# A rearranged opening: spare parts of q and k written whole and early, loads on two queues, text sum on VectorE

**Profiler page.** How to read it: one execution, slowest core, us unless ns; L and a number is a source line. 1 busy time by engine, 2 the same in 40 slices (tenths; PEclk the granted TensorE clock), 3 DMA queues, 4 the chain that set the end, 5 groups by cost and what they waited for, 6 DMA issues and landing times.

```text
span 1147.4 us, 17683 instructions
## 1 busy us (share of the span) xinstructions
PE 956.6 (83%) x5720; PEld 448.8 (39%) x5720; DVE 751.4 (65%) x1733; ACT 667.8 (58%) x1244; POOL 519.8 (45%) x537
## 2 busy tenths in 40 slices
PE   0620689999999999999999999999999999989754
PEld 0520334344444444443444444443444444434232
DVE  5210178568956786688766885679577866766724
ACT  4220277766765666766675677567666666666510
POOL 2689463325606751486227640756058514330230
PEclk9999899999998999999999999999999998999955
DMA  2200220220022201120123002300112011200000
GB/s 39 35 4 0 65 63 1 63 54 13 1 48 47 56 0 45 27 75 1 27 42 77 2 0 57 75 17 0 46 34 68 0 46 27 69 1 1 16 7 22
DMA packets 52794, 36.41 MB, mean 32 GB/s; under 512 B 39980, under 2 KB 48665, under 8 KB 52761
## 3 DMA queue, kind: packets, MB, share of 16 engines
q1 hardware_dynamic: 47864, 32.95, 12.1%
q0 software_dynamic: 4896, 3.05, 1.8%
HBM read 9.65 MB, written 4.97 MB: 13 GB/s over the span
## 4 chain that ended last, share of the span: by engine, by line
PE 51%; DVE 20%; issue 12%; POOL 10%; ACT 5%; SPq 1%; DMA 0%; DVEq 0%; POOLq 0%; ACTq 0%
PE slot L1457 20%; DVE negmax L1019 11%; PE o_acc L1471 10%; PE slot L1355 7%; PE slot L1348 7%; ACT e_flat L819 3%; POOL rows_flat L545 3%; DVE less L1075 2%; PE slot L1506 2%; PE slot L1444 2%; PE slot L1342 2%; DVE st_p L955 1%; POOL q L531 1%; POOL q L533 1%; DVE x2T L990 1%
## 5 line engine op out<-in xcount | busy, mean ns | idle before, releaser
L1019 DVE TENSOR_REDUCE negmax<-slot 123x1 f32<-123x861 f32 x448 | 464.5, 1049 | 232.6 <-PE slot L1459 226.6
L819 ACT ACTIVATE e_flat<-slot,negmax 123x861 f32<-123x861 f32 x448 | 436.7, 976 | 309.4 <-DVE negmax L1019 301.6
L1457 PE MATMUL slot<-k,q 64*123 64x430 f32 x896 | 422.1, 571 | 37.9 <-ACT e_flat L819 29.8
L1459 PE MATMUL slot<-k,q 64*123 64x431 f32 x896 | 422.9, 572 | 0.0
L1457 PEld LDWEIGHTS slot<-k,q 64*123 64x123 f32 x896 | 136.7, 184 | 233.0 <-issue 109.8
L1471 PE MATMUL o_acc<-e_flat,vs 123*32 123x349 f32 (+1 forms) x1792 | 188.2, 537 | 3.1 <-DVE vs L1036 2.3
L545 POOL DMA_INDIRECT rows_flat<-in_L_txt_tables,ids_now x153 | 151.6, 991 | 66.4 <-issue 63.0
L1459 PEld LDWEIGHTS slot<-k,q 64*123 64x123 f32 x896 | 136.8, 184 | 0.0
L615 POOL PARTITION_ALL_REDUCE edge<-edge x8 | 3.0, 377 | 233.4 <-issue 233.4
L1471 PEld LDWEIGHTS o_acc<-e_flat,vs 123*32 123x32 f32 x1792 | 47.7, 110 | 141.2 <-issue 133.8
L819 ACT ACTIVATION_READ_ACCUMULATOR e_flat<-slot,negmax 123x1 f32 x448 | 86.7, 193 | 0.0
(11 more groups left out here) (214 smaller groups left out, 1283.8 us busy)
## 6 DMA issues: line engine op xcount, KB each, us to landing
q<-qn SPq DMA_DIRECT2D x128, 107.6 KB
patches<-in_x SPq DMA_DIRECT2D x120, 49.0 KB
k<-kn SPq DMA_DIRECT2D x64, 53.9 KB
k<-kn SPq DMA_DIRECT2D x64, 53.8 KB
out<-o_c SPq DMA_DIRECT2D x16, 196.0 KB
rows_flat<-in_L_txt_tables,ids_now POOLq DMA_INDIRECT x153
out<-o_c SPq DMA_DIRECT2D x8, 215.2 KB
e_flat<-in_L_attn_W_qkv SPq DMA_DIRECT2D x1, 192.0 KB
```

The costliest lines, as they stand in the source:

```text
L819: j.drain(act.activation(e[:, s % 2, h, :, :], j.tile[0:P, FIRST:FIRST + NU].rearrange("p (t q) -> p t q", t=T), ACT.Exp, bias=negmax[:, s ...
L1019: dve.tensor_reduce(out=negmax[:, s % 2, h:h + 1], in_=j.tile[0:P, FIRST:FIRST + NU], axis=AX.X, op=ALU.max, negate=True).then_inc(negmax_ ...
L1457: pe.matmul(j.tile[0:P, FIRST:BANK], q2[g][0:HALF, h, cols], k2[g][0:HALF, h, 0:KA], start=True, stop=True)
L1459: j.fill(pe.matmul(j.tile[0:P, BANK:BANK + KB], q2[g][HALF:128, h, cols], k2[g][HALF:128, h, :], start=True, stop=True))
```

**Timings so far.**

| What, in the profiled execution | us |
|---|---|
| TensorE busy, whole span | 956.6 (83%) |
| VectorE busy, whole span | 751.4 (65%) |
| ScalarE busy, whole span | 667.8 (58%) |
| GpSimd busy, whole span | 519.8 (45%) |
| 12 patch loads of batch 0 issued on SyncE's queue | 1.27 to 11.74 |
| VectorE waits for patches in the middle of its hashing | 4.90 |
| GpSimd's constants done | 16.2 |
| ScalarE fills constant rows, then normalizes patches | 16.1 to 23.7, then 3.2 |
| ids of batch 0 ready; first gather starts | 33.2; 34.24 |
| silu product, token matmuls, eviction of batch 0 | 64.40 for 0.97; 65.42 for 2.87; 68.33 for 0.54 |
| GpSimd's sum of the 18 rows, start to end | 65.24 to 69.35 |
| Batch 1's patches: norm on ScalarE; transposes; embedding | 71.97 for 3.17; 75.29 for 2.82; 127.66 for 2.88 |
| q of batch 0: projection starts; loads that spread q start | 121.23; 125.39 |
| GpSimd busy from 80 to 110; the other engines | 29.2; 0 |

**Task.**

```python
def reference(x, x_txt, ...):
    # image: 8x8 patches of (3, 224, 224) -> 784 patches of 192 values
    tokens = layernorm(patches, ln1_g, ln1_b) @ W1 + b1
    tokens = layernorm(tokens, ln2_g, ln2_b)
    tokens = jnp.concatenate([tokens, tokens, tokens], axis=1)       # every image token three times
    h = silu(layernorm(tokens @ Wp1 + bp1, lnp_g, lnp_b)) @ Wp2 + bp2
    # text: 77 bytes, 18 rolling hashes (n = 3..20), one table row for each
    text = sum(tables[t][ids_t] for t in range(18)) / 19
    h = jnp.concatenate([h, text], axis=1)                           # (8, 3*784 + 77, 64)
    u = layernorm_plain(h)
    n = layernorm(u, ln_gamma, ln_beta)
    q, k, v = split(n @ W_qkv.T)                                     # 8 heads of 32
    attn = softmax(q @ k.T * 32 ** -0.5)
    out = einsum('bhij,bhid->bhjd', attn, v) * sigmoid(u @ W_gate.T + b_gate)
    h = h + u + out @ W_final.T + b_final
    w = layernorm_plain(h)
    return h + w + scatter(top_half(w @ wr + br), ffn(w))            # top 1214 of 2429 tokens
```

**Modification.**

- The spare parts: the whole of q2 is set to one in one memset for each half of the heads, and the whole of k2 to log 3 / 32 (0 for text keys) by copies of 64 rows each; the loads of q and k then overwrite their 32 rows. So 32 products of 1 and log 3 / 32 replace one of 1 and log 3. This is done right after the scales of batch 0's patches, ahead of the gathers. SyncE instead of TensorE waits for it.
- Fills: zeros and a new tile of ones are GpSimd's first memsets with a semaphore of their own, so that ScalarE's filling of rows need not wait for all constants; the first affine select follows, and the weights' spare rows are set late, with their own semaphore.
- Loads: half of batch 0's patch loads and W1 and Wp1 are issued from ScalarE's queue.
- The sum of batch 0's text rows is one reduction on VectorE, between the centering of y and the silu product.
- Batch 1's patch statistics, scales, norm, transposes and evictions stand behind those of u and n of batch 0 (on TensorE and ScalarE behind v).
- The spreading of q and k has a semaphore for each head, and loads are in an order by heads. In the prologue the gathers are split 4, 6, 8 instead of 8, 8, 2, and A5 goes ahead of W1 and W2.

```diff
-LOG3 = float(np.log(3.0))
+SPARE = D - DH
+LOG3 = float(np.log(3.0)) / SPARE
...
-    "prologue": ["W5", "W6", "P1", "P2", "W7", "P3", "A4", "W1", "W2", "A5", "W3", "W4", "A6", "A7",
-                 "A1", "A2", "A8", "A9", "q0", "k0", "v0", "A3"],
+    "prologue": ["W5", "W6", "P1", "P2", "W7", "P3", "A4", "A5", "W1", "W2", "W3", "W4", "A6", "A7",
+                 "A8", "A9", "q0", "k0", "v0", "A1", "A2", "A3"],
...
             load(tok_raw[:, :], x_txt, text_in)
-            load_patches(0)
+            load_patches(0, range(QW // 2))
...
-            sp.wait_ge(consts_ready, 1)
+            sp.wait_ge(weight_rows_ready, 1)
...
             def spread_quad(body, c, g):
 
+                def queries(h):
+                    for r in range(2):
+                        load(q2[g][HALF * r:HALF * r + DH, h, :], qn[DH * h:DH * h + DH, :], spread[g][h])
+
+                def keys(h):
+                    load(k2[g][0:DH, h, 0:KA], kn[DH * h:DH * h + DH, 0:KA], spread[g][h])
+                    load(k2[g][HALF:HALF + DH, h, :], kn[DH * h:DH * h + DH, KA:NU], spread[g][h])
+
                 Job(body, f"q{g}", c).wait_drained(sp)
-                for h in range(HQ):
-                    for r in range(2):
-                        load(q2[g][HALF * r:HALF * r + DH, h, :], qn[DH * h:DH * h + DH, :], spread[g])
+                queries(0)
+                queries(1)
                 Job(body, f"k{g}", c).wait_drained(sp)
                 for h in range(HQ):
-                    load(k2[g][0:DH, h, 0:KA], kn[DH * h:DH * h + DH, 0:KA], spread[g])
-                    load(k2[g][HALF:HALF + DH, h, :], kn[DH * h:DH * h + DH, KA:NU], spread[g])
+                    keys(h)
+                    if h + 2 < HQ:
+                        queries(h + 2)
...
                         place_text(0)
+                        sp.wait_ge(spare_rows_ready, 1)
                         spread_quad("prologue", 0, 0)
...
+            step(pool.memset(zeros7[:, :], 0.0))
+            pool.memset(ones[:, :], 1.0).then_inc(fill_ready, 1)
...
-            for tile in (wp1, wp2, wqkv, wgate, wroute, wh):
-                step(pool.memset(tile[D:KP, :], 0.0))
             step(pool.memset(ident[:, :], 0.0))
+            step(pool.affine_select(out=ident[:, :], in_=ident[:, :], compare_op=ALU.not_equal, fill=1.0,
+                                     base=0, pattern=[[-1, 128]], channel_multiplier=1))
...
+            for tile in (wp1, wp2, wqkv, wgate, wroute, wh):
+                step(pool.memset(tile[D:KP, :], 0.0))
+            pool.sem_inc(weight_rows_ready)
...
                 for g in range(2):
-                    for a in (DH, HALF + DH):
-                        step(pool.memset(q2[g][a:a + DH, :, :], 0.0))
-                        step(pool.memset(k2[g][a:a + DH, :, :], 0.0))
-                        step(pool.memset(q2[g][a:a + 1, :, :], 1.0))
-                    step(pool.tensor_copy(k2[g][DH:DH + 1, :, 0:KA],
-                                          log_copies[DH:DH + 1, 0:KA].unsqueeze(1).to_broadcast([1, HQ, KA])))
-                    step(pool.tensor_copy(k2[g][HALF + DH:HALF + DH + 1, :, :],
-                                          log_copies[HALF + DH:HALF + DH + 1, KA:NU].unsqueeze(1).to_broadcast([1, HQ, KB])))
+                    step(pool.memset(q2[g][:, :, :], 1.0))
+                    step(pool.tensor_copy(k2[g][0:HALF, :, 0:KA],
+                                          log_copies[0:HALF, 0:KA].unsqueeze(1).to_broadcast([HALF, HQ, KA])))
+                    step(pool.tensor_copy(k2[g][HALF:128, :, :],
+                                          log_copies[HALF:128, KA:NU].unsqueeze(1).to_broadcast([HALF, HQ, KB])))
...
             def prologue():
                 patch_scales(0)
-                gather(0, range(0, 8))
+                spare_rows()
+                gather(0, range(0, 4))
                 finish_norm("x", 0, x2, PI, x_normed)
-                gather(0, range(8, NS - 2))
+                gather(0, range(4, 10))
                 finish_norm("y", 0, y2, PI, y_normed)
-                gather(0, range(NS - 2, NS))
-                sum_text(0)
-                patch_scales(1)
-                spare_rows()
+                gather(0, range(10, NS))
                 finish_norm("u", 0, u, P, u_ready)
                 finish_norm("n", 0, n2, P, n_ready)
+                patch_scales(1)
                 make_hub(0)
                 gather(1, range(0, NS // 2))
...
-                act.wait_ge(consts_ready, 1)
+                act.wait_ge(fill_ready, 1)
...
+            def issue_loads():
+
+                for q in range(QW // 2, QW):
+                    for c in range(C):
+                        act.dma_start(patches[q:PI:QW, c, :, :],
+                                      x[0, c].rearrange("(r y) (q w) -> q r y w", y=PS, q=QW)[q]).then_inc(patches_in, 16)
...
             def prologue():
+                issue_loads()
                 fill_rows()
...
+            def sum_text():
+
+                dve.wait_ge(rows_in, 16 * NS)
+                chain(dve.tensor_reduce(out=text[:, :], in_=rows.rearrange("p n d -> p d n"), axis=AX.X, op=ALU.add))
+                chain.sync()
+                dve.tensor_scalar(text[:, :], text[:, :], 1.0 / (NS + 1), None, ALU.mult).then_inc(text_ready, 1)
...
                 embedded_center("y", 0)
-                patch_stats(1, range(T))
-                moments("p", 1, PI)
+                sum_text()
                 silu_product(0)
                 u_stats("prologue", 0, 0)
                 u_center(0)
                 n_stats(0)
                 n_center(0)
+                patch_stats(1, range(T))
+                moments("p", 1, PI)
                 pick_ids(1)
...
                 if t == 0:
-                    pe.wait_ge(spread[g], SPREAD * (b + 1))
+                    pe.wait_ge(spread[g][h], SPREAD * (b + 1))
...
-                patch_transposes("prologue", ("A1", "A2"), 0, 1)
                 u_transposes("prologue", 0, 0)
                 n_transposes("prologue", 0, 0)
                 Job("prologue", "W4", 0).wait_drained(pe)
                 query_key("prologue", 0, "q", 0)
                 query_key("prologue", 0, "k", 0)
                 values("prologue", 0, 0)
+                patch_transposes("prologue", ("A1", "A2"), 0, 1)
                 embed("prologue", ("A2", "A3"), 0)
-                pe.wait_ge(spare_rows_ready, 1)
```

More of the change, by code:

```diff
@@ L140, in build @@
         zeros7 = sb("zeros7", [128, T])
+        ones = sb("ones", [128, 1])
         ln1_gb = sb("ln1_gb", [FC, 2, 2])
@@ L247, in build @@
         text_in = sem("text_in")
+        fill_ready = sem("fill_ready")
+        weight_rows_ready = sem("weight_rows_ready")
         consts_ready = sem("consts_ready")
@@ L268, in build @@
         hub_ready = sem("hub_ready")
-        spread = [sem(f"quad{g}_spread") for g in range(2)]
+        spread = [[sem(f"quad{g}_head{h}_spread") for h in range(HQ)] for g in range(2)]
         spare_rows_ready = sem("spare_rows_ready")
@@ L295, in wait @@
                 eng.wait_ge(s, value)
-        SPREAD = 16 * 4 * HQ
+        SPREAD = 16 * 4
         HALF = 64
@@ L373, in build @@
         patch_tile = lambda t: patches[:, :, :, PS * t:PS * t + PS].rearrange("p c y x -> p (c y) x")
-        NTW, NW = 19, 15
+        NTW_SP, NTW_ACT, NW = 14, 5, 15
+        NTW = NTW_SP + NTW_ACT
         block = ctx.enter_context(nc.Block())
@@ L381, in load, with load_patches @@
                 sp.dma_start(dst, src, allow_slow_non_contiguous=elements).then_inc(s, 16)
-            def load_patches(b):
-                for q in range(QW):
+            def load_patches(b, columns=range(QW)):
+                for q in columns:
                     for c in range(C):
@@ L399, in _ @@
             column = lambda a: a.rearrange("(n a) -> n a", a=1)
-            w1_d = p["L0_tok_W1"].rearrange("(f c) n -> c f n", c=C)
-            for src, dst in ((w1_d, lambda a, b_, k: w1_raw[a:b_, k, :]),
-                             (p["L0_tok_ln1_g"].rearrange("(f c o) -> c f o", c=C, o=1), lambda a, b_, k: ln1_gb[a:b_, k, 0:1]),
+            for src, dst in ((p["L0_tok_ln1_g"].rearrange("(f c o) -> c f o", c=C, o=1), lambda a, b_, k: ln1_gb[a:b_, k, 0:1]),
                              (p["L0_tok_ln1_b"].rearrange("(f c o) -> c f o", c=C, o=1), lambda a, b_, k: ln1_gb[a:b_, k, 1:2])):
                 half = PS * PS // 2
[L406 to L411, removed]
+                load_w(dst(0, 2 * half, 0), src[0], True, 0)
+                load_w(dst(2 * half, 3 * half, 0), src[1, 0:half], True, 0)
+                load_w(dst(0, half, 1), src[1, half:2 * half], True, 0)
+                load_w(dst(half, 3 * half, 1), src[2], True, 0)
             for n, name in enumerate(("L0_tok_ln2_g", "L0_tok_ln2_b", "L0_tok_lnp_g", "L0_tok_lnp_b")):
@@ L432, in _ @@
             load_w(wh[D:D + 1, :], one(p["L0_ffn_b1"]))
-            assert count == [NTW, NW], count
+            assert count == [NTW_SP, NW], count
```

(56 more changed lines are left out.)

**Effect.** New time over old: 0.9755, so faster.

The changed kernel takes 1118.77 us, median of 4 runs (1115.86 to 1124.43), against 1145.19 (1141.9 to 1151.15) before: ratio 0.9755, 95% interval 0.972 to 0.9789. It is 26.4 us faster; 1098 to 1114 had been forecast, with 1106 as the likeliest. The profiled execution took 1124.43 us, its span is 1121.9 us, granted TensorE clock 0.955 on average.

What follows compares the result with a forecast made beforehand. Before the first scores the chain, not throughput, was taken as the bound, with GpSimd's spare-row fills to remove. 1144.1 minus 39.5 saved at u plus 1.5 given back made 1106 us, range 1098 to 1114.

Steps and rivals of the forecast that it cites:

- the fills were the hold-up: Before the scaling of u: GpSimd's filling of q2's and k2's spare rows, 71.9 to 110.1, is the item to remove.
- partitions cost nothing in them: GpSimd's spare-row memsets: price independent of partitions, 2.96 us for 32x3444 and 1x3444; written whole, 13.5 us with the log row.
- gathers would start near 31: Batch 0's gathers, after GpSimd's constants, scales and spare parts: start taken at 31 us, against 34.2 before.
- the case that the stall ends at a fixed time: GpSimd's stall before the first affine select: if its end is fixed, not moved with the select, gathers start near 36.
- u's scaling follows the first gather by 40 us: From gathers at 31, rows land 30.9 us later at 62; scaling of u starts near 71 instead of 110.4.
- The silu product did queue behind the text sum: On VectorE: product 1.0, token matmuls 2.9 and eviction 0.6 push u's statistics to about 68.5.
- batch 1's patch work, moved behind v, costs only 1.5 us: Between the values and first scores: norm 3.2, transposes 2.8, evictions and embedding 2.9 end about 1.5 us after k's loads did.
- per-head waits gain nothing: At the first scores: batch 1's patch work ends later than the wait for k's loads, so per-head waits gain nothing there.
- ones in q2 would lower TensorE's clock: Attention, 980 us: ones in 31 formerly zero rows lower the clock 4%, costing 40, ending near 1146; slower given 0.01.

**Why the forecast had the right direction and main cause, but a time 12.8 us too low.**

The main cause of the gain is that GpSimd no longer spends 38.2 us on spare rows between the text sum and the scaling of u. With the spare parts written whole, and nothing else changed, in their old place, the kernel took 1122.75 us (ratio 0.9804); written whole and moved ahead of the gathers, still with nothing else changed, 1120.06 (0.9768), where the whole change took 1118.77 (0.9755). With all of the change except the new fills, these written by parts and late as before, it took 1145.33 us against 1145.95 before (0.9989, interval 0.9955 to 1.0023). The forecast was 1106 us, within 1098 to 1114.

- **That the fills were the hold-up, and that partitions cost nothing in them: right.** 16 fills by parts took 38.2 us and 6 whole ones 13.8, each time with the two memsets that make the row of log 3; the forecast said 13.5. Most of the gain comes from this count alone: writing whole moved the first scores from 137.35 to 112.92 us.
- **That gathers would start near 31: wrong, 35.66.** This is the first term that failed. The forecast let GpSimd's constants end at about 13, since the stall of some 8 us before GpSimd's first affine select starts when the select is reached. It does: it ended at 9.34 instead of 12.93. But the six memsets and the other fills that used to run ahead of the stall now run behind it, so the constants ended at 16.0, as before (16.2). Then the scales took 4.4 us instead of 2.6, two of their small operations 0.72 and 1.60 us instead of 0.26 and 0.30, while VectorE ran its last two wide hash operations beside them. The fills ended at 34.45, and the gathers had to wait for them: with one memset (2.97 us) taken out from ahead of the gathers, they started at 32.12 and the first scores came 3.2 us earlier. The forecast also had a value near 36 for the case that the stall ends at a fixed time; that this is close to 35.66 is chance, as the stall did not end at a fixed time.
- **That u's scaling follows the first gather by 40 us: right in size** (40.25), in part because small misses cancel. The rows landed 31.7 us after the first gather instead of 30.9, and the text sum with its scaling took 2.2 us instead of 1.6. The scaling then began 1.8 us after u's statistics did, instead of about 2.5, as it needs only the moments and not the centred u. The silu product did queue behind the text sum.
- **That batch 1's patch work, moved behind v, costs only 1.5 us: wrong.** This is the second term. From the scaling of u to the first scores the kernel before needed 26.95 us (110.40 to 137.35), the changed one 32.85 (75.91 to 108.76): 5.9 us given back. Of the 4.4 us above the forecast, about 2.6 are the embedding, 0.7 its eviction, and about 1.2 lie ahead of batch 1's patch work, 0.8 of them in the q and k matmuls (5.90 us instead of 5.06), for a reason that stays open. The forecast priced the 28 embedding matmuls at 2.88 us, from a row in which they follow v's matmuls directly. Here TensorE had stood still for 4.25 us until the patch norm ended, its granted clock was 0.50 from there to the first scores, and they took 5.49. The forecast also left out that the first scores take the slot (the buffer for matmul results) that the embedding's eviction frees (0.55 us, and 0.14 until the start). With the patch work put back ahead of u and the rest of the change kept, the first scores started at 98.06 instead of 108.76, and the kernel took 1106.05 us. That this is the forecast's number is chance: gathers started at 35.37 there, and not at 31.
- **That per-head waits gain nothing: right for the kernel as changed only**, since its patch work ends later than the loads. With the patch work put back, the first scores started at 98.06 while the loads for the later heads were issued until 101.33, and came 22.4 us after the scaling of u began. In the kernels whose first scores wait for the loads of all four heads, it was 27.0 to 27.3. So the late patch work cost 10.4 us behind u (32.85 against 22.4), and the waits per head, with the new order of loads, had room to pay 4.5 of them. No run changes the waits alone, so that this room is theirs is argued and not shown.
- **That ones in q2 would lower TensorE's clock, which the forecast named as the way to a slower end: not seen.** The mean granted clock of a run does not tell it by itself (0.927 to 0.969 in the runs of before, 0.941 to 0.973 with the ones). From the first scores to the end the profiled executions took 1010.0 us before and 1004.0 to 1013.1 with the ones in it, where a clock lower by 4% was priced at 40 us.

The two failed terms add up to the miss at the first scores: 38.0 us earlier were forecast, 28.6 measured; 4.7 of the 9.4 lie in the start of the gathers (35.66 against 31) and 4.4 in what is given back (5.9 against 1.5). The remaining 2.2 us between 26.4 in the medians and 28.6 at the first scores lie inside the spread of the runs (1115.86 to 1124.43), and nothing here separates them. So the gain was 11.6 us smaller than the 38.0 forecast; the other 1.1 us of the 12.8 is the kernel before, which the forecast took at 1144.1 and which measured 1145.19.

What the forecast did not have at all is that GpSimd's fills and VectorE's hashing hold each other up. In the kernel with the early fills alone, the text hashing ended at 35.1 us instead of 23.3, as most of the small VectorE operations lasted until the fill beside them ended, and gathers started at 41.30. Made to wait until the hashing had ended, the same fills started 4.5 us later and gathers 3.1 us earlier. In the changed kernel, where VectorE waits 0.53 us for patches in its hashing instead of 4.90, the hashing ends at 20.57, just before the fills begin at 20.66, so little of that is paid there. The price is the 1.8 us by which GpSimd's scales grew. Gathers start at 35.66 instead of 41.30 and the scaling of u 4.8 us earlier than with the fills alone (75.91 against 80.68), but the late patch work takes this back: the first scores start at 108.01 with the fills alone and at 108.76 with everything.

**What to carry to other kernels.**

When one engine's setup work holds up the chain, first make it cheaper by the free size of its instructions, then ask where it fits: in this case GpSimd's fills ahead of a wait paid off most where no VectorE work that the wait depends on ran beside them. Price work that is moved by the clock of its new place, and see which buffer its end frees; work that was hidden under a wait costs its full length, and more, once it stands between the last producer and the first consumer. A start that has moved earlier is only worth what the next join lets through: here 34.5 us at u were 28.6 at the scores.

**What the runs showed of the hardware that was not expected.**

- A GpSimd memset of 3444 f32 elements for each partition takes 2.96 us on 1 or 32 partitions and 2.97 on 128.
- VectorE operations of 0.18 us took 3.06 beside a GpSimd memset and 1.50 beside a GpSimd copy; one with two SBUF inputs was held up by the copy (1.68) and not by the memset (0.23). It goes the other way too: beside VectorE's wide hash operations two small GpSimd operations took 0.72 and 1.60 us instead of 0.26 and 0.30.
- The first affine select on GpSimd is preceded by a stall of 7.20 to 8.00 us when it is reached at 1.6 us and of 7.04 to 8.01 when it is reached at 4.9 (four kernels each): the stall moves with the instruction. Its cause is not shown.
- 28 embedding matmuls took 2.88 us at a granted clock of 1.00 and 5.49 at 0.50, after a pause of TensorE of 4.25 us and 14 transposes.
